# Attention with channel-major outputs, norms in column tiles, and two passes moved to GpSimd

## What was changed

The outputs are made channel-major, as `heads` times `qT`, and kept in SBUF (`o_n`), instead of token-major and transposed later. The norms are made by column tiles of 32 (four token tiles beside each other in the array), kept, transposed once, clamped and inverted in token layout, rooted by ScalarE into a 16-fold spread copy, and transposed into the channel-major layout that scales `o_n`. GpSimd makes the half copy of xn (batch 3 on) and the rest of xT (batch 2 on). The projection goes half by half, and orders on all engines are changed.

```diff
-            def outputs(b, first):
-                ...
-                        last = pe.matmul(bank[6 + t // 2][:, at:at + P], qT[:, h, t * P:(t + 1) * P],
-                                         heads[:, h, 1, :], start=True, stop=True)
+            def values_times_q(b, h, first=False):
+                if h == 0 and not first:
+                    pe.wait_ge(proj_ready, b)
+                pe.matmul(bank[6 + h][:, :], heads[:, h, 1, :], qT[:, h, :], start=True, stop=True)\
+                    .then_inc(gq_in_psum, 1)
...
-                        last = pe.matmul(bank[3][:, at:at + HPT], qGq[:, h, t * P:(t + 1) * P], head_sel[:],
-                                         start=True, stop=True)
+                for h in range(KD):
+                    for t in range(NT):
+                        last = pe.matmul(bank[3][t * QUAD:(t + 1) * QUAD, 0:P], head_sel[:, h * QUAD:(h + 1) * QUAD],
+                                         qGq[:, h, t * P:(t + 1) * P], start=(h == 0), stop=(h == KD - 1),
+                                         tile_position=(0, t * QUAD), skip_group_check=True)
...
-            def transpose_o(b):
-                ...
+            def transpose_norms(b, first=False):
+                pe.wait_ge(norm_steps, b * NORM_STEPS + 1)
+                ...
+                pe.transpose(bank[3][:, P:2 * P], norm_t[:], ident[:]).then_inc(norm_in_psum, 1)
+            def spread_norms(b, h):
+                pe.wait_ge(norm_steps, b * NORM_STEPS + 2 + h)
+                for t in range(NT):
+                    last = pe.transpose(bank[4 + h][:, t * P:(t + 1) * P], qGq[:, h, t * P:(t + 1) * P], ident[:])
...
             def attention(b, ...):      # order of TensorE
                 gram_of_x; gram_times_q(b - 1)
+                values_times_q(b - 1, 0)
                 transpose_gram(b)
-                outputs(b - 1); norms(b - 1, first half)
+                values_times_q(b - 1, 1); norms(b - 1)
                 queries(b, half 0)
-                norms(b - 1, second half)
+                transpose_norms(b - 1); queries(b, half 1, first 3); value_sums (odd b)
                 gram_times_k(b)
-                value_sums (odd b); queries(b, half 1, first 3); transpose_o(b - 1)
+                spread_norms(b - 1, 0 and 1)
                 queries(b, half 1, last 3); head_products(b); projection(b - 1)
...
 GpSimd:
+            def halve_xn(b):
+                pool.wait_ge(xn_hi, b + 1)
+                nc.gpsimd.tensor_scalar(xn_half[:, :, 0:D], xn_r[:, 0, :, 0:D].bitcast(F32), 0.5, 1.0, ALU.mult, ALU.mult)
+            def rest_of_xT(b):
+                pool.wait_ge(xT_hi, b + 1)
+                nc.gpsimd.tensor_tensor(xT_r[:, 1], xT[:, b % 2], xT_r[:, 0].bitcast(F32), ALU.subtract)
...
 ScalarE:
-                if symmetric(b):
-                    act_fn(xn_half[:, :, 0:D], xn[:], ACT.Copy, scale=0.5)
+            def keep_norms(b):
+                act_fn(norm_t[:], bank[3][:, 0:P], ACT.Copy).then_inc(norm_steps, 1)
+            def keep_o(b, h, first):
+                act_fn(o_n[:, h, :], bank[6 + h][:, :], ACT.Copy).then_inc(o_kept, 1)
+            def root_norm(b, h):
+                act_fn(qGq[:, h, :].rearrange("p (a c) -> p a c", a=NT * HPT),
+                       nrm[:, h * NT * HPT:(h + 1) * NT * HPT].unsqueeze(2).to_broadcast([P, NT * HPT, P // HPT]),
+                       ACT.Sqrt, bias=zero_col[:]).then_inc(norm_steps, 1)
...
 VectorE:
+            def scale_o(b, h):
+                v.tensor_tensor(o_n[:, h, :], bank[4 + h][:, :], o_n[:, h, :], ALU.mult).then_inc(o_scaled, 1)
...
                 if odd:
                     keep_sums(b, it)
+                if back:
+                    scale_o(b - 1, 0)
                 ...
                 if front:
                     rest_of_gk(b)
                 if back:
+                    scale_o(b - 1, 1)
+                    rest_of_oT(b - 1, not odd, 0)
...
                 if following and back:
                     rest_of_xn(b + 1)
-                    rest_of_xT(b + 1, not odd)
```

More of the change, by code:

```diff
@@ L29, in attention_then_soft_moe @@
     DZ = D + 2
-    HPT = head_pick.shape[1]
+    QUAD = head_pick.shape[1] // KD
+    HPT = QUAD // 4
+    PRODUCTS_OF_Q = 2 * KD
+    NORM_STEPS = 1 + KD
     RING = 4
@@ L617, in _ @@
             load_x2(0)
-            for b in (B - 4, B - 3):
-                store_x2(b)
+            store_x2(B - 4)
             sp.wait_ge(y_ready, 1)
             load_x2(1)
-            store_x2(B - 2)
+            for b in (B - 3, B - 2):
+                store_x2(b)
             attention_finished(sp)
@@ L733, in _, with scale_slots @@
             nc.gpsimd.tensor_scalar(bout_bc[:], bout_bc[:], b_mean[:], None, ALU.subtract).then_inc(bout_centred, 1)
-            keep_stats(2)
-            pool.wait_ge(se_loaded, 64)
-            for h in range(HALVES):
+            def scale_slots(h):
                 for k in range(KD):
@@ L741, in _ @@
                                             ALU.mult).then_inc(se_step, 1)
+            keep_stats(2)
+            rest_of_xT(2)
             for b in range(3, B):
                 keep_stats(b)
+                halve_xn(b)
+                rest_of_xT(b)
+                if b == 3:
+                    pool.wait_ge(se_loaded, 64)
+                    for h in range(HALVES):
+                        scale_slots(h)
             def normalise_dispatch(b, m):
@@ L929, in queries, with gram_times_q, norms @@
                     last.then_inc(qT_in_psum, 1)
-            def gram_times_q(b, first, second):
+            def gram_times_q(b):
                 pe.wait_ge(heads_ready, b + 1)
-                if not first:
-                    pe.wait_ge(oT_split, b * KD)
                 for h in range(KD):
-                    last = pe.matmul(bank[4 + h][:, :], heads[:, h, 0, :], qT[:, h, :], start=True, stop=True)
-                last.then_inc(gq_in_psum, 1)
-            def outputs(b, first):
-                if not first:
+                    pe.matmul(bank[4 + h][:, :], heads[:, h, 0, :], qT[:, h, :], start=True, stop=True)\
+                        .then_inc(gq_in_psum, 1)
+            def values_times_q(b, h, first=False):
+                if h == 0 and not first:
                     pe.wait_ge(proj_ready, b)
-                for t in range(NT):
-                    for h in range(KD):
-                        at = (t % 2) * D + h * P
-                        last = pe.matmul(bank[6 + t // 2][:, at:at + P], qT[:, h, t * P:(t + 1) * P],
-                                         heads[:, h, 1, :], start=True, stop=True)
-                last.then_inc(o_in_psum, 1)
-            def norms(b, begin=0, end=NT, sums=None):
+                pe.matmul(bank[6 + h][:, :], heads[:, h, 1, :], qT[:, h, :], start=True, stop=True)\
+                    .then_inc(gq_in_psum, 1)
+            def norms(b, sums=None):
                 pe.wait_ge(qGq_ready, b + 1)
@@ new lines, in norms @@
+                last.then_inc(norm_in_psum, 1)
+            def transpose_norms(b, first=False):
+                pe.wait_ge(norm_steps, b * NORM_STEPS + 1)
+                if not first:
+                    pe.wait_ge(norm_clamped, b)
+                pe.transpose(bank[3][:, P:2 * P], norm_t[:], ident[:]).then_inc(norm_in_psum, 1)
[3 more added lines that the diff above has]
+                    last = pe.transpose(bank[4 + h][:, t * P:(t + 1) * P], qGq[:, h, t * P:(t + 1) * P], ident[:])
+                last.then_inc(inv_in_psum, 1)
@@ L974, in projection @@
             def projection(b):
-                pe.wait_ge(oT_split, b * KD + 1)
                 pe.wait_ge(wout_split, 1)
[L977 to L984, removed]
+                for h in range(KD):
+                    pe.wait_ge(oT_split, b * KD + h + 1)
+                    for t in range(NT):
+                        for n, (i, j) in enumerate(PASSES):
+                            last = pe.matmul(bank[6 + t // 2][:, (t % 2) * D:(t % 2 + 1) * D],
+                                             oT_r[:, i, h, t * P:(t + 1) * P], wout_r[:, j, h, :],
+                                             start=(h == 0 and n == 0 and t % 2 == 0),
+                                             stop=(h == KD - 1 and n == len(PASSES) - 1), skip_group_check=True)
@@ L995, in attention @@
                 if back:
-                    outputs(b - 1, first_back)
-                    norms(b - 1, 0, NT // 2, None if odd and not is_batch(b, 1) else sums_through(b - 1, True, it))
+                    values_times_q(b - 1, 1)
+                    norms(b - 1, None if odd and not is_batch(b, 1) else sums_through(b - 1, True, it))
                 queries(b, odd, it, 0)
                 if back:
-                    norms(b - 1, NT // 2, NT)
+                    transpose_norms(b - 1, first_back)
+                    queries(b, odd, it, 1, end=3)
+                    if odd:
+                        value_sums(b)
                 gram_times_k(b)
                 if back:
```

(174 more changed lines are left out.)

57 lines of the change are left out of this document (25 added, 32 removed).

## The computation

```python
qkv = einsum('bnm,om->bno', layernorm(x), w_qkv)       # q, k, v: 16 heads of 16
dots = einsum('bhid,bhjd->bhij', q, k)
norm = sqrt(sum(dots * dots, axis=-1, keepdims=True))
attn = dots / maximum(norm, 1e-12) * norm_g + norm_b
out = einsum('bhij,bhjd->bhid', attn, v)               # then 256 channels again
x = x + layernorm(einsum('bnm,om->bno', out, w_out) + b_out)
# then soft MoE: 8 experts, 128 slots each, and a second residual layernorm
```

## The kernel as it stood

| What | Value |
|---|---|
| Time, median of 3 runs | 817.55 us (817.19 to 817.61) |
| Span of the profiled execution | 815.9 us |
| TensorE busy (matmul) | 807.2 us, 99% |
| VectorE, ScalarE, GpSimd busy | 695.4, 629.5, 175.9 us |
| TensorE / VectorE / ScalarE / GpSimd busy, 78 to 98 us | 20.00 / 18.29 / 14.81 / 0.77 us |
| Gram·q, two fp32 products (four records) of 512 columns: from its start to the next step's | 1.72 us |
| Eight transposes of o, start to the next step's start | 0.80 and 1.01 us |
| Rest of xT on VectorE (L2085), 128x1024, mean of four from 58 to 152 us | 1.226 us |
| Half copy of xn on ScalarE (L1372), 128x1024, mean | 1.072 us |
| Granted TensorE clock | 1.00 throughout |

### Profiler output for the unedited kernel

How to read it: one execution, slowest core, us unless ns; L and a number is a source line. 1 busy time by engine, 2 the same in 40 slices (tenths; PEclk the granted TensorE clock), 3 DMA queues, 4 the chain that set the end, 5 groups by cost and what they waited for, 6 DMA issues and landing times.

```text
span 815.9 us, 16587 instructions
## 1 busy us (share of the span) xinstructions
PE 807.2 (99%) x5186; PEld 719.5 (88%) x5186; DVE 695.4 (85%) x1349; ACT 629.5 (77%) x1269; POOL 175.9 (22%) x231
## 2 busy tenths in 40 slices
PE   8999999999999999999999999999999999999997
PEld 7988889888788888887989999999999999999997
DVE  8799989799989989988958888888988889487776
ACT  5577677657777887789668888989898888777775
POOL 0320000033223433452420414141413132000000
PEclk9999999999999999999999999999999999999999
DMA  9422231102223252225003020110202020376893
GB/s 297 158 78 79 89 117 32 48 27 92 103 104 116 91 206 91 78 91 196 24 1 104 1 74 31 46 57 13 90 0 103 0 103 0 104 249 201 275 299 110
DMA packets 55299, 81.16 MB, mean 99 GB/s; under 512 B 3408, under 2 KB 34000, under 8 KB 55120
## 3 DMA queue, kind: packets, MB, share of 16 engines
q1 hardware_dynamic: 55248, 80.53, 29.1%
HBM read 55.35 MB, written 25.17 MB: 99 GB/s over the span
## 4 chain that ended last, share of the span: by engine, by line
PE 91%; DVE 5%; ACT 2%; issue 1%; DMA 1%; SPq 0%; DVEq 0%; ACTq 0%
PE bank L1195 22%; PE bank L1239 17%; PE bank L1304 11%; PE bank L1057 10%; PE bank L1082 10%; PE bank L1066 3%; PE bank L1187 3%; PE bank L926 2%; PE bank L982 2%; PE bank L959 1%; PE bank L854 1%; PE bank L947 1%; PE bank L937 1%; PE bank L876 1%; PE bank L887 1%
## 5 line engine op out<-in xcount | busy, mean ns | idle before, releaser
L1195 PEld LDWEIGHTS bank<-w_r,act_r 128*128 128x128 f32 x1536 | 199.3, 190 | 11.3 <-issue 0.7
L1195 PE MATMUL bank<-w_r,act_r 128*128 128x256 f32 x1536 | 202.7, 282 | 0.0
L1082 PE MATMUL bank<-disp_r,y_r 128*128 128x512 f32 x384 | 103.2, 405 | 0.5 <-DVE disp_r L2351 0.2
L1057 PE MATMUL bank<-yT_r,snT 128*128 128x512 f32 x384 | 100.3, 397 | 0.0
L2563 DVE TENSOR_TENSOR act_r<-act,act_r 128x512 fp32r<-128x512 f32 x112 | 83.1, 748 | 19.2 <-ACT act_r L1766 19.2
L1304 PE MATMUL bank<-eo_r,comb_r 128*128 128x258 f32 x768 | 92.1, 282 | 0.0
L1304 PEld LDWEIGHTS bank<-eo_r,comb_r 128*128 128x128 f32 x768 | 92.0, 189 | 0.0
L1239 PE MATMUL bank<-snT,w_op 128*128 128x512 f32 x336 | 87.7, 395 | 0.2 <-DVE act L2557 0.2
L1057 PEld LDWEIGHTS bank<-yT_r,snT 128*128 128x128 f32 x384 | 71.6, 188 | 16.4 <-issue 0.5
L1082 PEld LDWEIGHTS bank<-disp_r,y_r 128*128 128x128 f32 x384 | 67.7, 189 | 12.9 <-DVE disp_r L2351 0.8
L1766 ACT ACTIVATE act_r<-act 128x512 fp32r<-128x512 f32 x112 | 70.9, 633 | 10.1
(11 more groups left out here) (235 smaller groups left out, 1645.6 us busy)
## 6 DMA issues: line engine op xcount, KB each, us to landing
combine_scratch<-comb SPq DMA_DIRECT2D x64, 256.0 KB, 2.0
stage<-in_w SPq DMA_DIRECT2D x16, 1024.0 KB, 5.2
stage<-combine_scratch SPq DMA_DIRECT2D x4, 2048.0 KB, 9.1
snT<-combine_scratch SPq DMA_DIRECT2D x4, 2048.0 KB, 9.4
slots_eo<-in_x_t SPq DMA_DIRECT2D x8, 512.0 KB, 6.3
x_scratch<-stage SPq DMA_DIRECT2D x8, 512.0 KB, 3.2
x<-x_scratch SPq DMA_DIRECT2D x8, 512.0 KB, 4.0
x_d<-x_scratch SPq DMA_DIRECT2D x8, 512.0 KB, 9.4
```

Of the source, the lines that this page charges most:

```text
L1057: last = pe.matmul(bank[m % 2][:, :], snT[:, i, k, m * S:(m + 1) * S], yT_r[:, j, k, :], start=(n == 0), stop=(n == len(steps) - 1))
L1082: last = pe.matmul(bank[4 + k][:, :], y_r[:, i, t, k * P:(k + 1) * P], disp_r[h][:, j, t, :], start=(n == 0), stop=(n == len(fill_steps) - 1))
L1195: done = pe.matmul(bank[BH + 2 * f + c // 2][:, (c % 2) * D:(c % 2 + 1) * D], act_r[:, tile, a, c * S:(c + 1) * S], w2_r[:, w, j, :], star ...
```

## Measured

Slower: a run takes 0.52% more time than it did.

| | before | after |
|---|---|---|
| Time, median of 4 runs | 817.38 us (817.19 to 817.61) | 821.41 us (821.02 to 822.16) |
| Ratio, 95% interval | 1 | 1.0052 (1.0038 to 1.0067) |
| Span of the profiled execution | 815.9 us | 818.9 us |
| TensorE / VectorE / ScalarE / GpSimd busy | 807.2 / 695.4 / 629.5 / 175.9 us | 801.8 / 689.5 / 643.0 / 198.5 us |

The kernel is 0.5% slower, 4.0 us by the medians. The profiled execution of after is the shortest of its four, and its span is 3.0 us longer than that of before, so the traces show 3.0 us of it. TensorE is busy for 5.4 us less, and yet the kernel takes longer: TensorE now waits.

The account below looks back on a forecast made before the run. TensorE, busy 20.00 of 20 us, was taken to bound the attention stage; about 7 us saved over eight batches, with waits of 5 us given back, left about 2 us, hence 815.5 us, range 808 to 822.

Parts of the forecast that it names:

- The norms in column groups cost 0.5 to 0.8 us if the groups overlap.: Sixteen norm records per batch on TensorE: 0.5 to 0.8 us if the four column groups overlap, 1.7 us one after the other.
- The way that was named to a slower kernel: Column groups of the norms run one after the other while the collisions remain: about 823 us; chance of slower 0.28.
- Everything but the norms is about even.: TensorE work per batch: removed outputs (1.79 us) and o transposes (0.8 to 1.0) against added V·q (1.72) and transposes (0.11, 0.86).
- TensorE bounds the stage, so the saving is 0.9 us in each of eight batches, about 7 us.: Attention stage: TensorE busy 20.00 of 20 us, so cheaper norms save 0.9 us in each of eight batches, about 7 us.
- I put the waits at 5 us in all.: New waits given back, from GpSimd's collisions and from scale_o ahead of the rest of gk: 5 us in all.
- The term for the wait before the head products: scale_o stands ahead of the rest of gk on DVE with fewer products to cover it: about 0.5 us.
- the one for GpSimd colliding with VectorE's split of xn: Before the Gram product, GpSimd's new passes collide with the split of xn: up to about 1 us in five symmetric batches.

## Afterwards

### Why the prediction was wrong

The forecast was 815.5 us, 2 us faster than before; the kernel took 821.41, 4.0 us slower. That it lies inside the range of 808 to 822 is no merit: the saving did not come, and the costliest stretch stood in no term of the sum.

**Main cause.** The changed handover to the mixture, where the last batch's back half is woven into the first logits, costs 3.3 of the 4.0 us: with the old code and orders there, and every attention round as changed, the kernel took 818.15 us. The attention rounds, which should have paid for it, gave next to nothing: the eighth Gram product starts 0.86 us earlier than before, and the last round loses 0.69 us of that.

**"The norms in column groups cost 0.5 to 0.8 us if the groups overlap."** Right. They took 0.57 us for sixteen records, and 1.66 before. The Trainium skill says in "TensorE: Matmul & The Clock Gate", section "Why this matters for your kernels", that small-M products put at different 32-partition outputs run at the same time; the 0.57 us agree. The way that was named to a slower kernel, that the groups would run one after the other, did not happen.

**"Everything but the norms is about even."** Right for the work itself: in a steady round the new transposes take 0.84 us where those of o took 0.94. V·q takes 1.98 against 1.79 for the old outputs, by a wait for VectorE behind it.

**"TensorE bounds the stage, so the saving is 0.9 us in each of eight batches, about 7 us."** This is the step that failed, and it failed twice. In the steady rounds TensorE was busy all the time and yet not the sole bound: with half of the norm products left out of the old kernel, 0.83 us in each of eight batches, it took 814.20 us, 3.25 less where 6.6 was taken away. TensorE then waited for ScalarE to free the bank of the queries (2.1 us) and for the split Gram matrix (0.8 us). And the eighth batch, whose back half is the handover, was counted as one more saving, where it cost 3.3 us. There the first dispatch transpose waited 1.8 us for GpSimd's normalised weights, in after:

```profile
159.42 0.16 DVE L2416 RECIPROCAL rz_disp<-z_disp 128x1 f32<-128x1 f32 x1
159.75 1.08 POOL L770 TENSOR_SCALAR slots_eo<-slots_eo,rz_disp 128x512 f32<-128x512 f32 x1 [30.69 <-DVE rz_disp L2416]
...
160.89 0.66 PE L1085 MATMUL bank<-ident,slots_eo 128*128 128x128 f32 x4 [1.82 <-POOL slots_eo L770]
```

and in before:

```profile
158.95 0.16 DVE L2346 RECIPROCAL rz_disp<-z_disp 128x1 f32<-128x1 f32 x1 [0.67 <-ACT slots_eo L1605]
...
160.03 0.66 PE L1066 MATMUL bank<-ident,slots_eo 128*128 128x128 f32 x4
```

That transpose starts 0.86 us later than before, although the first logits start 0.17 us earlier (148.03 against 148.20), so 1.0 us of the 3.3 had arisen by then. The handover's orders on ScalarE and VectorE were in the diff and not costed at all.

**"I put the waits at 5 us in all."** Mis-sized as a sum, and 5 us is less than its own terms at their full size (up to 1 us in five batches and 0.5 us in each). In a steady round the stretches that grew did so by 1.3 us together, where 5 us over eight batches is 0.6. The term for the wait before the head products, 0.5 us, was near (that stretch grew by 0.63 us a round), and the one for GpSimd colliding with VectorE's split of xn, up to about 1 us a round, too large: the stretch of the projection, with the wait ahead of the Gram product, grew by 0.26 us, and with both passes back on their old engines it was 2.87 us in place of 3.09. What was left out: the last round, where the head products wait 1.6 us, and the handover. There, moving the roots of x2 behind the exponentials added two loads of ScalarE's table, 1.28 us each; with the roots made without a switch the kernel took 819.81 us, 1.6 less. How the rest of the handover's loss, 1.7 us, divides between the added ScalarE work (keeping the norms and o, roots of 1.3 us in place of 0.35) and the new orders is open; two swaps of VectorE's order there changed nothing (821.35 us).

**Why the waits could not simply be ordered away.** In a round, VectorE splits gk, which the head products read, and scales and splits the output, which the projection reads, both under the same few TensorE products. With the rest of gk put ahead of the first scaling the kernel took 824.53 us: the wait of the head products went, and the projection waited instead. The Trainium skill warns in "TensorEngine Tiling (Array Packing)", section "PSUM Bottleneck", that after a 4x gain on TensorE the copies out of PSUM may become the bottleneck. This case agrees in part: with the norms at 0.57 us in place of 1.66, the head products wait for VectorE's pass that makes the rest of gk out of its bank, 4.4 us in all; and in the old kernel with less norm work, TensorE waited for ScalarE's copy of the queries.

### What to carry to other kernels

An engine that shows busy 100% of a stretch isn't thereby the only bound: before counting work removed from it in full, put the time between two steps that depend on each other through another engine beside the work that lies between them, since the removed work may be that cover. A cheap test is to leave the work out of the old kernel and see how much comes back: here half, and in the steady rounds a third. Cost the passage between stages by itself when its orders are changed, and look for a ScalarE function that is moved between functions of another table.

### What the runs showed of the hardware

- Sixteen records over 128x32 stationary tiles and 128 moving columns, in four column groups, cost TensorE 0.57 us, 0.036 us a record (115.65 to 116.22 us in after); with a full 128x128 stationary and 8 moving columns they cost 0.10 us a record (0.81 and 0.85 us for eight, before).
- A load of ScalarE's table shows as 1.28 us, and the next function starts right behind it (172.46 to 173.76 us in after).
- A VectorE pass with two inputs in SBUF was lengthened beside a GpSimd pass that also has two: 0.74 us became 1.49 and 2.01 (in the kernel with both moved passes put back). Beside GpSimd's half copy, which has one, and the start of its rest of xT, the rest of xn went from 1.22 to 1.50 us.
- The same code in the same rounds took 17.53 to 18.01 us a round in single traces of four kernels, so a difference of 0.1 us a round between two traces is no result.
